# Copying the input to the output in one DRAM transfer, and reloading each weight matrix in one transfer

### What is the reference?

```python
x = x + 0.5 * ffn(layernorm(x), qweights, scales, biases, lora_a, lora_b, ...)
x = x + mixer(layernorm(x), ...)          # a Mamba-2 block
x = x + 0.5 * ffn(layernorm(x), qweights, scales, biases, lora_a, lora_b, ...)

def ffn(x):                               # three blocks, six 1024x1024 weights
    h = x
    for blk in range(3):
        y = qlora_linear(h, 2 * blk)      # (q/7.5 - 1)*scale, plus bias, plus a rank-32 LoRA term
        y = gelu(layernorm(y) * g + b)
        h = qlora_linear(y, 2 * blk + 1) + h
    return h
```

### What was edited?

The 16 stores of the input to the output from `xstage` become one transfer from DRAM to DRAM on GpSimd's queue, issued ahead of the loads. In the last FFN, the eight transfers of 256 KB that reload one weight matrix become one transfer of 2 MB, which is recorded as the writer of `wb<slot>_0` alone.

```diff
+        p.dma("gpsimd", out_t, xin, writes=("xd",))
         for k in range(16):
             sl = xstage[:, (k % 2) * NT:(k % 2 + 1) * NT]
             dc, Hh = k // 2, k % 2
             src = xin[dc * 128:(dc + 1) * 128, Hh * NT:(Hh + 1) * NT]
-            dst = out_t[dc * 128:(dc + 1) * 128, Hh * NT:(Hh + 1) * NT]
             p.dma("sync", sl, src, writes=("xs%d" % (k % 2),))
             p.op("vector", lambda e, s=sl, d=xb[:, dc * T + Hh * NT: dc * T + Hh * NT + NT]:
                  e.tensor_copy(out=d, in_=s), reads=("xs%d" % (k % 2),), writes=("xb",))
-            p.dma("gpsimd", dst, sl, reads=("xs%d" % (k % 2),), writes=("xd",))
...
             def stream_weight(w):
                 slot = w % 2
-                for dc in range(8):
-                    dst = wbuf[:, slot * 8 * D + dc * D: slot * 8 * D + (dc + 1) * D]
-                    p.dma("scalar", dst, wdq[w, dc * 128:(dc + 1) * 128, :],
-                          reads=("wdq%d" % w,), writes=("wb%d_%d" % (slot, dc),))
+                p.dma("scalar",
+                      wbuf[:, slot * 8 * D: (slot + 1) * 8 * D]
+                      .rearrange("p (g n) -> p g n", n=D),
+                      wdq[w].rearrange("(g p) n -> p g n", p=128),
+                      reads=("wdq%d" % w,), writes=("wb%d_0" % slot,))
```

### Where does the old version spend its time?

One profiled execution on the slowest core, in us unless ns is written; L12 is line 12 of the kernel. 1 busy time (PEld: TensorE's weight loads), 2 busy tenths in 40 slices (PEclk: granted clock), 3 DMA queues, 4 the chain that ended last, 5 costly groups with the idle time before them and its releaser, 6 DMA issues.

```text
span 5440.3 us, 27193 instructions; the slowest of 8 cores (5417.0 to 5440.3 us)
## 1 busy us (share of the span) xinstructions
PE 2058.4 (38%) x8681; PEld 847.2 (16%) x8832; DVE 1228.0 (23%) x1407; ACT 747.7 (14%) x786; POOL 358.6 (7%) x574
## 2 busy tenths in 40 slices
PE   0147074362100256521122333333333324767660
PEld 0012021121000122200001211211111111222220
DVE  1312112122311101100001433343334323212122
ACT  0222132230100110000000000000001003222220
POOL 0000000000010010122220000000000000000000
PEclk9678587686555688855555556655666657888785
DMA  4210401301144112200101102211221131000003
GB/s 146 98 57 4 145 7 45 106 0 70 68 131 130 50 51 67 71 32 31 35 32 53 44 27 62 53 36 35 53 62 28 43 111 31 10 22 16 16 4 116
DMA packets 262891, 299.10 MB, mean 55 GB/s; under 512 B 175552, under 2 KB 198336, under 8 KB 262720
## 3 DMA queue, kind: packets, MB, share of 16 engines
q1 hardware_dynamic: 55728, 147.75, 8.8%
q10 hardware_dynamic: 175248, 64.04, 4.7%
q0 software_dynamic: 31776, 85.56, 3.9%
HBM read 210.97 MB, written 85.52 MB: 54 GB/s over the span
## 4 chain that ended last, share of the span: by engine, by line
DMA 34%; PE 29%; DVE 17%; issue 10%; ACT 8%; POOL 1%; DVEq 1%; another core or an unknown queue 0%; SPq 0%; ACTq 0%; POOLq 0%
PE fy L260 14%; DMA xtm_d<-myr 8%; PE P L260 8%; DMA out<-xstage 5%; DMA xstage<-out 5%; PE fs L260 4%; DMA sr<-srt 3%; DMA winb_d<-mgb 3%; DMA qi<-wqt 3%; ACT gbuf L510 2%; DMA zsil_d<-mgb 2%; PE PT L260 2%; DVE wio L926 1%; DVE wio L921 1%; DVE y L503 1%
## 5 line engine op out<-in xcount | busy, mean ns | idle before, releaser
L260 PE MATMUL fy<-hb,wbuf 128*128 128x512 bf16 x1500 | 354.1, 387 | 403.4 <-ACT mid_sb L419 400.4
L260 PE MATMUL fy<-gbuf,wbuf 128*128 128x512 bf16 x1500 | 344.4, 379 | 18.7 <-ACT mid_sb L419 15.7
L260 PEld LDWEIGHTS fy<-hb,wbuf 128*128 128x128 bf16 x1536 | 151.0, 99 | 594.7 <-issue 425.1
L260 PE MATMUL P<-wzb,hb 128*128 128x512 bf16 x501 | 133.7, 421 | 226.4 <-DMA wzb<-winb_d 169.2
L260 PE MATMUL fs<-gbuf,la_sb 128*32 128x512 bf16 x192 | 70.1, 544 | 390.5 <-ACT gbuf L510 390.5
L260 PE MATMUL P<-prebuf,cdg 128*128 128x512 bf16 x279 | 99.7, 534 | 310.5 <-DVE cdg L800 309.0
L527 DVE SCALAR_TENSOR_TENSOR hb<-fy,bc_sb,hb 128x1024 bf16<-128x1024 f32 x96 | 123.2, 1284 | 392.2 <-PE fy L260 392.2
L130 POOL DMA_DIRECT2D out<-xstage x112 | 62.8, 561 | 1860.3 <-DVE xstage L543 1344.6
L260 PEld LDWEIGHTS fy<-gbuf,wbuf 128*128 128x128 bf16 x1536 | 142.6, 98 | 215.6 <-issue 57.0
L130 POOL DMA_DIRECT2D xtm_d<-myr x256 | 137.5, 538 | 499.3 <-DMA xtm_d<-myr 380.3
L953 ACT ACTIVATE mgb<-P 128x512 bf16<-128x512 f32 x64 | 38.2, 597 | 898.5 <-PE P L260 898.5
(11 more groups left out here) (156 smaller groups left out, 3039.9 us busy)
## 6 DMA issues: line engine op xcount, KB each, us to landing
out<-xstage POOLq DMA_DIRECT2D x48, 512.0 KB, 2.9
qi<-wqt SPq DMA_DIRECT2D x48, 512.0 KB, 3.6
sr<-srt SPq DMA_DIRECT2D x48, 512.0 KB, 3.5
xstage<-out SPq DMA_DIRECT2D x48, 512.0 KB, 3.6
wio<-win SPq DMA_DIRECT2D x32, 512.0 KB, 4.0
wob<-woutb_d ACTq DMA_DIRECT2D x32, 512.0 KB, 4.5
wdq<-wbuf POOLq DMA_DIRECT2D x48, 256.0 KB, 2.6
wbuf<-wdq ACTq DMA_DIRECT2D x48, 256.0 KB, 2.6
```

Of the source, the lines that this page charges most:

```text
L260: e.matmul(out=o, lhsT=a, rhs=b, start=s1, stop=s2)
```

### What were the times without the change?

| | before |
|---|---|
| time, median of 3 runs | 5469.46 us (5451.25 to 5499.81) |
| time of the profiled execution | 5441.89 us |
| its span, slowest core (core 6) | 5440.3 us |
| spans of the 8 cores | 5417.0 to 5440.3 us |
| mean granted TensorE clock of the cores | 0.677 to 0.682 |
| PE busy | 2058.4 us, 38% |
| DVE busy | 1228.0 us, 23% |
| ACT busy | 747.7 us, 14% |
| DMA's share of the chain that ended last | 34% |

### Did it help?

Faster: a run takes 0.82% less time than it did.

The changed kernel takes 5437.83 us, the median of 25 runs (5390.29 to 5582.0), against 5474.84 us for the kernel before, the median of 26 runs (5432.98 to 5608.29). The ratio is 0.9918 with a 95% interval of 0.9884 to 0.9952: 0.8% faster, or 45 us of 5469 (26 to 63 us by the interval). The ratio leaves disturbed executions out, so it is not the quotient of the two medians. The profiled execution took 5407.27 us, its slowest core 5405.7 us.

The account below looks back on a forecast made before the run. The prediction took the start and the last FFN's weight reloads to be bound by DMA latency. Gains of 48 us at the start and 26 us at two block changes sum to 74 us, giving 5396 us, between 5365 and 5432 us.

Parts of the forecast that it names:

- the gain at the start: Start of the kernel, loads before the first matmul: without stores between them they end after about 78 us, 48 us less.
- What bounds the two places: Start and last FFN: DMA latency; load and store alternate at about 7 us a chunk, and a weight's reloads wait for each other.
- The gain at the block changes: Last FFN, two block changes: one reload transfer lands during the next matmuls, so ScalarE's cast comes 13 us earlier each time.
- 18 us to the first landing: Start of the kernel: the time until the first load lands, 18 us of the forecast 78 us.
- the 4.2 us: Start of the kernel: estimated time per chunk with the 8 MB copy running beside the loads, counted 14 times.
- The sum: Whole kernel: 48 us at the start plus 26 us in the last FFN, 74 us less.
- What follows is a chain: After the first matmul: the work is a chain, so the start's 48 us gain carries through to the end.
- The way to end slower: Start: copy goes first, loads exceed 9 us, first matmul near 185 us; costs 58 us, less 26: 5500 us; chance 0.03.

### Why was the prediction half right?

The outcome: 5396 us was forecast, between 5365 and 5432 us. The measured ratio, applied to the 5469.46 us of before, gives 5425 us, inside the range; but "faster by over 1%", which had a chance of 0.75, did not come, since 0.8% is within 1% (0.22). The range is weak support for the working behind it: with 26 us from the last FFN, the gain at the start could have shrunk from the forecast 48 us to 11 us without leaving it.

The main cause of the outcome: the change gives 32.6 us in the last FFN, where a weight's reload no longer holds up ScalarE (25.1 us of it, at two block changes), and only 14.2 us at the start, because the 8 MB copy keeps the DMA engines 94% busy for the first 56.7 us and the loads get their turn behind it. With the same copy issued behind the loads, the first matmul came at 62.4 us in place of 114.5 us, and the ratio to the kernel before went from 0.9918 to 0.9796 (interval 0.9764 to 0.9828).

- **What bounds the two places: right.** The prediction said that both are DMA latency in series: at the start each load waits for a store, and at the block changes eight reloads wait for each other. With the stores gone, a chunk takes (114.5 - 72.2) / 15 = 2.8 us from the first cast on, where it had taken (128.7 - 21.0) / 15 = 7.2 us.
- **The gain at the block changes: right.** Predicted were 13 us twice, 26 us, for eight reloads on ScalarE's queue that each wait for the one before. In the trace of before (core 6, first change) each reload behind the first of its weight is issued within 0.1 us of the landing of the one before. The wait that went away measured 13.0 and 12.1 us, the whole stretch from cast to cast 13.9 and 12.3 us, and with the reload alone changed the ratio was 0.993 (interval 0.99 to 0.9961). The last FFN gained 6 us more in this pair of traces, 3.4 us of it in the two stretches right behind the changes; the section on the hardware shows one source of it. The rest is not explained, and with the reload alone changed it did not come again: cores 0 to 3 gained 22 us in the last FFN, where they gain 27 us in the pair of traces here.
- **The gain at the start: the wrong step.** The prediction put 4.2 us on a chunk, "18 us to the first landing and 14 times 4.2 us make about 78 us, 48 us less". (18 and 58.8 make 77, a slip of 1 us.) The contention was seen, but sized as if copy and loads shared the engines freely from 18 us on, and no working was given for the 4.2 us. Two terms were wrong, in opposite directions. In fact the first chunk was cast at a mean of 72.2 us, since the copy alone takes 55.1 us (152 GB/s) with the engines almost full, and the constants that were queued ahead of the chunks come next; then the loads ran at 2.8 us a chunk, faster than the forecast 4.2 us. The first matmul came at 114.5 us and the gain was 14.2 us. The sum was therefore 47 us by its two measured terms in place of 74 us, and 45 us at the end.
- **What the sum lacked.** The copy had no term of its own, only a share in the 4.2 us a chunk. The engine time it takes in the kernel after is 44.7% of 16 engines for 112 us, 50 us, next to 35.5%, 40 us, for the loads and constants. These two alone make 90 us, before the idle gaps of loads that go two at a time. The trace of the kernel before has no large transfer from DRAM to DRAM from which the price could have been read.
- **It is not the size of the copy's pieces.** With the copy written as 4 KB rows in place of pieces of 64 KB, the first cast came at 50.9 us in place of 72.2 us, but the first matmul at 115.2 us: the order changed, the sum did not. On the order, the Trainium skill ("DMA: Bandwidth & Descriptors", section "Queues, rings and completion order") says that a DMA engine serves its queues in turn and changes over only at the end of a packet. The 21 us that the smaller pieces won at the first cast agree with that.
- **What follows is a chain, so that a gain at the start carries through: borne out for the large gain, not shown for the small one.** With the copy behind the loads, 46.2 of the 52.1 us were left at the last stored weight, 850 us on (973.5 against 1019.7 us), and the ratio fell by 0.0122, which is 67 us of 5469, with some 18 us of doubt on either ratio; at the end of the one profiled execution of each it was 36 us (5349.6 against 5385.6 us). Of the 14.2 us at the first matmul, 12.4 us are left at the first reload of the last FFN; but the stretch between varies by more than that from trace to trace, and with the copy alone changed the ratio was 0.996 (interval 0.9911 to 1.0009).
- **The way to end slower: its mechanism came, its price did not.** The prediction's rival had the copy take the DMA engines first, each load take over 9 us, and the first matmul begin near 185 us. The copy did go first, but it ends at 57 us, and the loads behind it are quicker than before. The price did not follow from its own terms either: 18 us and 14 times 9 us make 144 us, a loss of 17 us and not of 58; 185 us would need 12 us a chunk.

Left open is what holds the copy at 152 GB/s, the DMA engines or the DRAM that all eight cores read at the same time; with the loads out of its way it landed in 45.1 us, which is 186 GB/s. Open too is whether one large transfer is needed at the block changes: the change removed the waits between the eight reloads together with their number, and eight reloads that do not wait for each other were not run.

### What carries over to other kernels?

A transfer that no one waits for is free only if the DMA engines have time for it: before a bulk copy is put next to loads that everything waits for, work out its share of the DMA engines, and issue it where the engines idle, behind those loads. Where several transfers fill one buffer under one semaphore, look for waits on the semaphore's newest count: here they turned eight reloads of 2.6 us into a row of 20 us on ScalarE's queue, with the work that ScalarE had next standing behind them. Judge such a change by when the data is first used, not by the number of transfers.

### What did the runs show of the hardware?

The stall at the block change, where TensorE waited for the cast behind the reloads, cost more than its length. In the kernel before, TensorE stood idle for 14.25 us and then needed 5.76 us for sixteen matmuls, for which it needs 3.61 us in the changed kernel, after 1.24 us of idling. TensorE in order of time in the kernel before:

```profile
4801.84 5.76 PE L260 MATMUL fy<-hb,wbuf 128*128 128x512 bf16 x16 [14.25 <-ACT mid_sb L419]
```

The windows of 4 us show the granted clock behind it, in the kernel before:

```profile
4788.00:4792.00 4.00, 0.00 (x0) 0.00 (x0) 0.00 (x0) 0.00 (x0) 0.00 (x0) 1.00 0.40 131
4792.00:4796.00 4.00, 0.00 (x0) 0.00 (x0) 0.00 (x0) 0.00 (x0) 0.00 (x0) 0.57 0.28 70
4796.00:4800.00 4.00, 0.00 (x0) 0.00 (x0) 0.00 (x0) 0.00 (x0) 0.00 (x0) 0.50 0.37 126
4800.00:4804.00 4.00, 2.17 (x6) 0.82 (x7) 0.00 (x0) 1.00 (x1) 0.00 (x0) 0.50 0.20 70
4804.00:4808.00 4.00, 4.00 (x14) 1.33 (x12) 0.00 (x0) 0.00 (x0) 0.00 (x0) 0.72 0.00 0
4808.00:4812.00 4.00, 3.84 (x18) 1.59 (x18) 0.00 (x0) 2.23 (x2) 0.00 (x0) 1.00 0.00 0
```

and where the same matmuls run in the kernel after:

```profile
4788.00:4792.00 4.00, 4.00 (x19) 1.59 (x18) 0.00 (x0) 0.32 (x1) 0.00 (x0) 1.00 0.17 63
```

With TensorE idle the clock fell from 1.00 (2.4 GHz) to 0.50 (1.2 GHz), was still there when the matmuls began, and came back to 1.00 within the window from 4804 us (0.72 on average), while they ran. Without the long gap they run at 1.00 from the start. That is 2.2 us at one such place (5.76 - 3.61), a gain that the prediction had not counted; as means over the cores the sixteen matmuls took 5.97 us at the first change and 5.40 us at the second, and 3.61 us at both in the kernel after. Not every low clock comes from this stall: the sixteen matmuls just ahead of it, which took 5.30 us in the kernel before and 3.61 us on the core shown here, take one or the other of these times from core to core in both kernels.

Also not expected: a copy from DRAM to DRAM in pieces of 64 KB all but stops loads in rows of 4 KB that run beside it. From 10 to 40 us the loads' queue moved 0.02 MB in the changed kernel, and a 64 KB constant issued at 2.9 us needed 53.2 us to land, where it had needed 2.9 us in the kernel before. With the copy in rows of 4 KB the loads' queue moved 1.81 MB in the same 30 us.
